# Gate logits of a mixture layer taken from the inputs and the attention rows, scaled and shifted afterwards, with no transposes of the normalised rows in the loop

## The chip, the cores and the metric

The kernel runs on one core of a Trainium2 chip. The metric is the device time of one execution in microseconds (us); lower is better. The engines are named as the profile names them: PE is TensorE's matmul, PEld its weight load, DVE is VectorE, ACT is ScalarE, POOL is GpSimd, SP is SyncE, which issues most of the DMAs.

## The reference, cut to what matters

Eight sequences of 2048 rows of 256 channels pass through an attention with 64 landmarks per head (16 heads), a layer normalisation, and a mixture of eight experts of which two serve each row; a second layer normalisation ends it.

```python
attn = landmark_attention(x)                  # [8, 2048, 256], divided by its own sums
h    = x + (attn @ Wo.T + bo)
x1   = (h - mean(h)) / sqrt(var(h) + 1e-5)    # per row
...
gate_logits = x1 @ Wg.T + bg                  # eight logits per row
topk_vals, topk_idx = top_k(gate_logits, 2)
gate_w = softmax(topk_vals)
out = sum over the two chosen experts e of gate_w[e] * (x1 @ We[e].T + be[e])
y   = layernorm(x1 + out)
```

## The kernel before

The 16384 rows go through three stages. The first, up to some 565 us, makes the keys' and the values' sums and inverts the landmark matrices. The second is the loop that the change touches: 32 chunks of 512 rows (`CH`), each of four tiles of 128 rows (`TPC`), four chunks to a sequence (the code calls a sequence a batch). The third runs 156 tiles of 128 rows through their pair of experts; its first 28 tiles stand inside the last turns of the loop (`EARLY`).

Nothing schedules the loop but the order in which the program writes its steps, engine by engine: each engine runs its own queue in order and waits on semaphores where a step needs another engine. One turn `p` works on several chunks at once: chunk n = p+5 gets its queries, q = p+3 its distances and exponentials, q-1 its denominators and its attention product, a = p+2 its division by the denominators, c = p+1 its output projection, residual and normalisation, and p itself its gate.

The steps of a turn that the change and the prediction name are these.

- PE: `denominators(q-1, 0)` (L1827), `query_dists(q, 0)` (L1791, L1794), `denominators(q-1, 1)`, `attention(q-1, 0)` (L1842), `x1_transposes(p)` (L1871: eight transposes of the normalised rows into banks 0 and 1), `output_projection(c)` (L349 to L351 and L1859, into the same two banks), `attention(q-1, 1)`, `gate_logits(p)` (L1885), `logit_transpose(p)` (L1894), `query_dists(q, 1)`, `queries(n, 0)`, `ranks(p)` (L1903, L1905: how many rows before this one chose the same pair), `queries(n, 1)`. Where a new sequence begins, `z_transposes` (L1801) and `landmark_solve` (L1811) stand ahead of `ranks`.
- DVE: a clamp of the exponentials in four pieces (L1234), `residual(c)` (L1277, two halves), `row_stats(c)` (L1285, L1289), `gates_begin(p)` and `choices(p)` (L1298 to L1318: bias, the two largest logits, which pair it is), `normalise_rows(c)` (L1453, half of the rows; ACT does the others, L893), `gates_end(p)` (L1328 to L1336), `find_places(p)` (L1344 to L1352: where each row goes), `normalise(a)` (L1266: attention times the inverse sums, two halves), `queries_lo(n)` (L1027), `invert_denominators(a+1)` (L1256, L1258), and at a new sequence `landmark_values` (L1243 to L1247) and `landmarks_of_batch` (L1225, L1226).
- ACT: `attn_hi(a)` (L879) rounds the divided attention, `x1_copy(p+1)` (L902) moves the transposes out of banks 0 and 1, then exponentials (L862) and copies of the attention (L872), `query_hi` (L886), `save_logits` (L912), `gate_exp` (L920).
- POOL: `split_lo` (L634), `ln1` (L624 to L627: scale and shift of the normalisation), the scatters of finished rows (L655), and `attn_lo(a)` (L641), the low part of the divided attention; `output_projection` of the next turn needs it.
- SP: stores and spreads the inverse sums (L478, L488), loads x for the queries (L495) and for the residual (L502).

The tile `attn` holds the divided attention and is the place to which the inverse sums are spread first, so one buffer serves both.

## Time and profile before

| | |
|---|---|
| three timed runs | 1587.82, 1586.33 and 1578.73 us, median 1586.33 |
| profiled execution, its own time | 1580.57 us |
| its span, first to last instruction | 1578.8 us |
| busy share of the span | PE 84%, DVE 70%, ACT 61%, POOL 36% |
| granted TensorE clock, mean | 0.952 of full speed |

The shares are means over stages with different limits. Durations below come from the profiled execution, so sums are made against its 1580.57 us; it lies 0.4% under the median of the three timed runs.

### The profile page before, as it was taken

How to read it: one execution, taken by the hardware profiler on the slowest of the kernel's cores; microseconds unless marked ns; L12 is line 12 of the kernel's file. 1: busy time of each engine (PE TensorE's matmuls, PEld its weight loads, DVE VectorE, ACT ScalarE, POOL GpSimd, SP SyncE). 2: the span in 40 equal slices, each digit the busy share in tenths (PEclk: the TensorE clock that was granted, in tenths of full speed). 3: DMA queues.
4: the chain of work that ended last, by engine and by line, in shares of the span. 5: the costliest groups of instructions: out<-in, count | busy, mean ns of one | idle time of the engine just before them, and what ended most of it. 6: DMA issues, size and time to landing. Idle time of an engine off the chain costs nothing.

```text
span 1578.8 us, 46516 instructions
## 1 busy us (share of the span) xinstructions
PE 1328.1 (84%) x17920; PEld 1077.0 (68%) x17920; DVE 1106.1 (70%) x3374; ACT 968.7 (61%) x1713; POOL 568.1 (36%) x588
## 2 busy tenths in 40 slices
PE   4798899998998978888888888888876768999894
PEld 3577787887887855655556565655644668888894
DVE  4498873588974366878787777787776656666673
ACT  2466666676775557676767676767653335555564
POOL 2000000000000003565656555555554345666666
PEclk9799999999999999999999999999997879999997
DMA  3888888786779552253333333333324135554442
GB/s 111 143 177 155 186 188 162 165 185 147 175 186 175 126 182 78 102 206 118 120 111 123 110 123 110 121 111 125 108 81 138 58 95 163 169 156 140 137 135 76
DMA packets 178796, 216.16 MB, mean 137 GB/s; under 512 B 59026, under 2 KB 117140, under 8 KB 177684
## 3 DMA queue, kind: packets, MB, share of 16 engines
q1 hardware_dynamic: 164756, 175.15, 44.2%
q0 software_dynamic: 13824, 38.03, 6.7%
q8 instruction: 148, 2.42, 0.7%
q14 instruction: 68, 0.56, 0.1%
HBM read 107.47 MB, written 53.86 MB: 102 GB/s over the span
## 4 chain that ended last, share of the span: by engine, by line
PE 49%; DVE 28%; issue 11%; SPq 4%; DMA 3%; ACT 3%; POOL 1%; DVEq 0%; POOLq 0%; ACTq 0%
PE bank L349 10%; PE bank L351 9%; PE bank L350 9%; PE bank L1681 3%; PE bank L1697 3%; DVE phi L1234 3%; PE bank L1682 2%; PE bank L1917 2%; DVE st L1285 2%; DVE phi L1081 2%; PE bank L1827 2%; PE bank L1871 2%; DVE inversion L1109 2%; PE bank L1842 2%; PE bank L1708 1%
## 5 line engine op out<-in xcount | busy, mean ns | idle before, releaser
L634 POOL TENSOR_TENSOR xl<-x_raw,xh 128x512 fp32r<-128x512 f32 x60 | 78.9, 1336 | 673.6 <-ACT xh L886 673.6
L862 ACT ACTIVATE phi<-bank,nlt,invt 128x512 f32<-128x512 f32 x256 | 185.2, 785 | 54.0 <-PE bank L1794 51.9
L739 ACT ACTIVATE phi<-bank,invt 128x512 f32<-128x512 f32 x256 | 163.0, 685 | 85.8 <-PE bank L1682 85.3
L655 POOL DMA_INDIRECT rows_dram<-x,place_i x128 | 143.0, 1117 | 136.3 <-DVE place_i L1352 103.3
L673 POOL DMA_INDIRECT out<-phi,tile_to x156 | 152.7, 979 | 51.2 <-issue 36.8
L1681 PE MATMUL bank<-l_hh,k_hl 128*128 128x256 f32 x512 | 147.4, 318 | 22.9 <-DVE l_lo L1073 10.9
L1081 DVE TENSOR_SCALAR phi<-phi,phi_max,phi_min 128x1024 f32<-128x1024 f32 x128 | 103.7, 810 | 85.8 <-ACT phi L739 85.5
L945 ACT ACTIVATE phi<-bank,tile_g 128x256 f32<-128x256 f32 x156 | 69.0, 474 | 131.5 <-PE bank L351 86.0
L1234 DVE TENSOR_SCALAR phi<-phi,phi_max,phi_min 128x1024 f32<-128x1024 f32 x128 | 105.5, 826 | 62.4 <-ACT phi L862 62.3
L1476 DVE SCALAR_TENSOR_TENSOR phi<-bank,tile_g,phi 128x256 f32<-128x256 f32 x156 | 70.4, 478 | 97.4 <-ACT phi L945 68.8
L1682 PE MATMUL bank<-l_lo,k_ha 128*128 128x256 f32 x512 | 133.7, 292 | 0.0
L1681 PEld LDWEIGHTS bank<-l_hh,k_hl 128*128 128x128 f32 x512 | 101.3, 198 | 38.8 <-issue 17.2
L349 PE MATMUL bank<-xh,wh 128*128 128x512 f32 x260 | 113.4, 436 | 15.1 <-issue 7.6
L350 PE MATMUL bank<-xh,wl 128*128 128x512 f32 x260 | 105.8, 407 | 0.0
L351 PE MATMUL bank<-xl,wh 128*128 128x512 f32 x260 | 105.6, 406 | 0.0
L1682 PEld LDWEIGHTS bank<-l_lo,k_ha 128*128 128x128 f32 x512 | 102.6, 200 | 0.0
L641 POOL TENSOR_TENSOR attn_l<-attn,attn_h 128x512 fp32r<-128x512 f32 x64 | 93.3, 1477 | 25.6 <-ACT attn_h L879 25.6
L349 PE MATMUL bank<-weh,kh 128*128 x320 | 96.7, 302 | 6.2 <-issue 4.6
L1827 PEld LDWEIGHTS bank<-phi,y_cur 128*32 128x32 f32 x2048 | 54.1, 112 | 68.7 <-DVE phi L1234 35.9
L1697 PE MATMUL bank<-phi,v_aug 128*32 128x64 f32 x4096 | 86.3, 225 | 14.5 <-DVE phi L1081 11.5
L350 PE MATMUL bank<-weh,kl 128*128 x320 | 93.3, 292 | 4.5 <-issue 4.4
L349 PE MATMUL bank<-wh,attn_h 128*128 128x256 f32 x256 | 74.5, 291 | 26.8 <-issue 26.8
(274 smaller groups left out, 4112.3 us busy)
## 6 DMA issues: line engine op xcount, KB each, us to landing
x_raw<-in_xT SPq DMA_DIRECT2D x64, 512.0 KB, 4.6
tile_in<-rows_dram SPq DMA_DIRECT2D x156, 130.0 KB
x_tok<-in_x SPq DMA_DIRECT2D x32, 512.0 KB, 5.0
attn<-den_dram SPq DMA_DIRECT2D x64, 256.0 KB
k_hl<-attn_h SPq DMA_DIRECT2D x32, 256.0 KB
k_ha<-attn_h SPq DMA_DIRECT2D x32, 256.0 KB
k_hl<-attn_l SPq DMA_DIRECT2D x32, 256.0 KB
k_ha<-key_aug SPq DMA_DIRECT2D x128, 64.0 KB, 3.2
```

What stands on the lines that cost most here:

```text
L349: nc.tensor.matmul(outp, ah, bh, start=first, stop=False)
L350: nc.tensor.matmul(outp, al, bh, start=False, stop=False)
L351: return nc.tensor.matmul(outp, ah, bl, start=False, stop=last)
L655: nc.gpsimd.indirect_dma_start(out=rows_dram, out_offset=bass.IndirectOffsetOnAxis(ap=place_i[:, p % 2, t:t + 1].bitcast(u32), axis=0), in ...
L673: nc.gpsimd.indirect_dma_start(out=out, out_offset=bass.IndirectOffsetOnAxis(ap=tile_to[:, t:t + 1].bitcast(u32), axis=0), in_=mixed[m % O ...
L739: nc.scalar.activation(phi[:, n], bank[6 + s][:], ACT.Exp, scale=invt[:]).then_inc(exp_done, 1)
L862: nc.scalar.activation(phi[:, i], bank[4 + i % 4][:], ACT.Exp, bias=nlt[:, c // CPB, i:i + 1], scale=invt[:]).then_inc(qexp_done, 1)
L1081: V.tensor_scalar(tile, tile, phi_max[:], phi_min[:], ALU.min, ALU.max).then_inc(phi_ready, 1)
L1234: V.tensor_scalar(two, two, phi_max[:], phi_min[:], ALU.min, ALU.max).then_inc(qphi_ready, 2)
L1681: mm(dst, k_hl[at][:, g, tok], wide(hh), start=True, stop=False)
L1682: last = mm(dst, k_ha[at][:, g, tok], wide(lo), start=False, stop=True)
L1697: last = mm(bank[5][32 * j:32 * j + 32, g * NL:(g + 1) * NL], v_aug[at][:, t, head, :], phi[:, 2 * t + s, hs * NL:(hs + 1) * NL], start=(f ...
```

## The change

The normalisation of a row is a scale and a shift: x1 = h·rs + nm, with rs and nm per row. So x1 @ Wg.T = rs·(h @ Wg.T) + nm·(sum of Wg over the channels), and h @ Wg.T = x @ Wg.T + attn @ (Wg·Wo).T + Wg·bo. The changed kernel computes Wg·Wo, the sums of Wg and Wg·bo once (`gate_weights` on PE, `gate_constants` on DVE, in turn p = -4). In the loop, `gate_logits(c)` multiplies x, loaded with its channels on the partitions into the tile `x_T` (512 KB per chunk, `load_gate_x`), and the divided attention `attn`, one turn earlier than before and ahead of `output_projection(c)`. `x1_transposes` and `x1_copy` are gone. `logit_transpose` becomes a product with a selection of 32 columns and stands behind `queries(n, 0)`; `ranks(p)` stands ahead of `queries(n, 0)` and uses bank 3 instead of bank 2. DVE reads the logits in `gates_read(c)`, behind `find_places(p)`; scaling, shifting, `gates_begin(p)` and `choices(p)` come in the next turn, at its start. POOL computes the shift nm·sum(Wg) + bg at the end of `ln1`. ACT takes `gate_exp` earlier. SP spreads the inverse sums of a chunk only when `gate_logits` of the chunk before has read `attn`. In the first turns SP also loads Wo and bo by rows for `gate_weights`.

```diff
                 sp.wait_ge(inv_stored, 16 * (c + 1))
+                sp.wait_ge(logits_done, c)
...
+            def load_gate_x(c):
...
+                sp.wait_ge(logits_done, c)
+                sp.dma_start(x_T[:], xT_v[:, :, c * CH:(c + 1) * CH]).then_inc(xT_loaded, 16)
...
+            sp.dma_start(gate_in, gate_rows.rearrange("(k p) n -> p k n", p=P)).then_inc(gate_loaded, 16)
...
                 spread_inverses(a + 1)
+                load_gate_x(a + 1)
...
                 layernorm_coefs(mv1, ve1, rs1, nt1, nm1, slice(0, TPC)).then_inc(ln1_coef, 1)
+                pool.wait_ge(gate_set, 1)
+                pool.wait_ge(ln1_coef, c + 1)
+                own.then(nc.gpsimd.tensor_tensor(gate_shift[:], rep(wg_sum[:], 1, TPC), rep(nm1[:], 2, E), ALU.mult))
+                nc.gpsimd.tensor_tensor(gate_shift[:], gate_shift[:], rep(bg_sb[:], 1, TPC), ALU.add).then_inc(shift_ready, 1)
...
-                x1_copy(p + 1, 0)
-                x1_copy(p + 1, 1)
                 q_exps(q + 1, range(0, 2))
                 save_attention(q, 0)
                 q_exps(q + 1, range(2, 4))
+                gate_exp(p + 1)
                 if n > 0:
                     query_hi(n + 1, 1)
-                save_logits(p + 1)
+                save_logits(c + 1)
                 save_attention(q, 1)
                 q_exps(q + 1, range(4, 6))
-                gate_exp(p + 1)
...
+            def gates_read(c):
...
+                dve.wait_ge(gate_done, c + 1)
+                logit = bank[2][:, GATES:GATES + TPC * E].rearrange("p (t e) -> p t e", t=TPC)
+                V.tensor_tensor(lg[:], logit, rep(bo_gate[:], 1, TPC), ALU.add).then_inc(gate_read, 1)
             def gates_begin(p):
...
                 dve.wait_ge(gate_read, p + 1)
+                dve.wait_ge(shift_ready, p + 1)
+                own.then(V.tensor_tensor(lg[:], lg[:], rep(rs1[:], 2, E), ALU.mult))
+                own.then(V.tensor_tensor(lg[:], lg[:], gate_shift[:], ALU.add))
...
                 n, q, a, c = p + 5, p + 3, p + 2, p + 1
+                gates_begin(p)
+                choices(p)
                 q_clamp(q, range(0, 2))
                 residual(c, c % X1)
                 row_stats(c, c % X1)
-                gates_begin(p)
-                choices(p)
+                q_clamp(q, range(2, 4))
+                gates_end(p)
+                find_places(p)
+                gates_read(c)
                 normalise_rows(c, c % X1)
-                q_clamp(q, range(2, 4))
...
-                gates_end(p)
-                find_places(p)
                 q_clamp(q, range(4, 6))
                 normalise(a, 0)
...
                     pe.wait_ge(attn_saved, 2 * CPB * b - 2)
+                    pe.wait_ge(ranks_read, CPB * (b - 1) + 1)
...
                 pe.wait_ge(qphi_ready, PAIRS * c + 4 * half + 4)
-                if c >= 3:
-                    pe.wait_ge(ranks_read, c - 2)
-                else:
-                    pe.wait_ge(den_read, c)
+                pe.wait_ge(den_read, c)
+                if c >= 2:
+                    pe.wait_ge(gate_read, c - 1)
...
                 pe.wait_ge(attnl_ready, 2 * (p + 1))
-                pe.wait_ge(x1c_ready, 2 * p)
...
+            def gate_weights():
...
+                for i, left in enumerate(lefts):
+                    for k in range(KC):
+                        last = mm(bank[2][:, E * i:E * (i + 1)], left(k), wg_raw[:, k], start=(k == 0), stop=(k == KC - 1))
...
+            def gate_logits(c):
...
+                pe.wait_ge(xT_loaded, 16 * (c + 1))
+                pe.wait_ge(attn_ready, 2 * (c + 1))
+                pe.wait_ge(logits_saved, c)
+                pe.wait_ge(den_read, min(c + 2, NCH))
+                for i, (weights, values) in enumerate(((wg_s, x_T), (wgo, attn))):
+                    for k in range(KC):
+                        for t in range(TPC):
+                            last = mm(bank[2][32 * t:32 * t + 32, 0:P], weights[:, k], values[:, k, t * P:(t + 1) * P],
+                                      start=(i + k == 0), stop=(i + k == KC))
...
                 pe.wait_ge(chosen_ready, p + 1)
-                rank = bank[2][:, RANKS:RANKS + (TPC + 1) * COMBOS]
+                pe.wait_ge(attn_saved, min(2 * (p + 3), 2 * NCH))
+                rank = bank[3][:, 0:(TPC + 1) * COMBOS]
...
                 attention(q - 1, 0)
-                x1_transposes(p, 0)
-                x1_transposes(p, 1)
...
+                gate_logits(c)
                 output_projection(c, 0)
                 output_projection(c, 1)
                 attention(q - 1, 1)
-                gate_logits(p)
-                logit_transpose(p)
                 query_dists(q, 1)
+                ranks(p)
                 queries(n, 0)
                 if begins_batch(q + 1):
                     z_transposes((q + 1) // CPB)
                 if begins_batch(q + 1):
                     landmark_solve((q + 1) // CPB)
-                ranks(p)
+                logit_transpose(c)
                 queries(n, 1)
```

DVE at the start of a turn in the middle of the loop, from the inverse sums to the statistics, before (lg holds the logits, gd the difference of the two largest, x_1 the rows of a chunk):

```order
L1258 RECIPROCAL den_inv<-den_inv 128x128 [waits den_read]
L1234 TENSOR_SCALAR phi<-phi,phi_max,phi_min 128x1024 [waits qexp_done]
L1277 TENSOR_TENSOR x_1<-bank,x_tok 128x256 [waits wo_done,scattered1,xt_loaded]
...
L1289 BN_AGGR mv<-st 128x2 [waits dve_step]
L1289 BN_AGGR mv<-st 128x2 x3
L1298 TENSOR_TENSOR lg<-bank,bg_sb 128x32 [waits gate_done]
L1302 MAX m<-lg 128x8 [waits gate_read]
...
L1318 TENSOR_TENSOR marks<-cst,code 128x112 [waits dve_step]
L1453 TENSOR_SCALAR x_1<-x_1,rs,nm 128x256 [waits ln1_coef]
```

And now:

```order
L1269 RECIPROCAL den_inv<-den_inv 128x128 [waits den_read]
...
L1317 TENSOR_TENSOR lg<-lg,rs 128x32 [waits shift_ready,gate_read]
L1318 TENSOR_TENSOR lg<-lg,gate_shift 128x32 [waits dve_step]
L1321 MAX m<-lg 128x8 [waits dve_step]
...
L1337 TENSOR_TENSOR marks<-cst,code 128x112 [waits dve_step]
L1245 TENSOR_SCALAR phi<-phi,phi_max,phi_min 128x1024 [waits qexp_done]
L1288 TENSOR_TENSOR x_1<-bank,x_tok 128x256 [waits wo_done,scattered1,xt_loaded]
```

The logits, the maxima and the marks have moved from behind the statistics to a place ahead of the clamp and the residual, and the first of them waits for POOL's shift and for the read of the turn before.

DVE behind the places of the rows, before:

```order
L1352 CAST place_i<-place 128x4 [waits scattered1,dve_step]
L1234 TENSOR_SCALAR phi<-phi,phi_max,phi_min 128x1024 [waits qexp_done]
L1266 TENSOR_TENSOR attn<-attn_raw,attn 128x512 [waits inv_spread,attn_saved]
```

And now:

```order
L1371 CAST place_i<-place 128x4 [waits scattered1,dve_step]
L1309 TENSOR_TENSOR lg<-bank,bo_gate 128x32 [waits gate_done]
L1480 TENSOR_SCALAR x_1<-x_1,rs,nm 128x256 [waits ln1_coef]
L1480 TENSOR_SCALAR x_1<-x_1,rs,nm 128x256
L1245 TENSOR_SCALAR phi<-phi,phi_max,phi_min 128x1024 [waits qexp_done]
L1277 TENSOR_TENSOR attn<-attn_raw,attn 128x512 [waits inv_spread,attn_saved]
```

The read of the logits, which waits for PE's `logit_transpose`, and the scaling of the rows have come between the places and the last clamps.

PE from the first attention half to the output projection, before (x_2 the normalised rows, x_T their transposes, cst the identity and the constants):

```order
L1842 MATMUL bank<-phi,y_cur 32x512 [waits attn_saved,y_ready,qphi_ready]
L1842 MATMUL bank<-phi,y_cur 32x512 x3
L1871 MATMUL bank<-cst,x_2 128x128 [waits ql_done,x1_ready0]
L1871 MATMUL bank<-cst,x_2 128x128 x3
L1871 MATMUL bank<-cst,x_2 128x128 [waits ql_done,x1_ready1]
L1871 MATMUL bank<-cst,x_2 128x128 x3
```

And now:

```order
L1875 MATMUL bank<-phi,y_cur 32x512 [waits attn_saved,ranks_read,y_ready,qphi_ready]
L1875 MATMUL bank<-phi,y_cur 32x512 x3
L1915 MATMUL bank<-x_T,wg_s 32x128 [waits logits_saved,den_read,attn_ready,xT_loaded]
L1915 MATMUL bank<-x_T,wg_s 32x128 x7
L1915 MATMUL bank<-attn,wgo 32x128 x8
L355 MATMUL bank<-wh,attn_h 128x256 [waits bo_ready,ql_done,attnl_ready]
```

Sixteen narrow products for the gate have taken the place of the eight transposes, and the projection behind them no longer waits for ACT's copies.

## Rows read from the trace of the kernel before

**Rows 1.** The page: shares of the chain of waits, and gigabytes per second by slice.

```profile
PE 49%; DVE 28%; issue 11%; SPq 4%; DMA 3%; ACT 3%; POOL 1%; DVEq 0%; POOLq 0%; ACTq 0%
GB/s 111 143 177 155 186 188 162 165 185 147 175 186 175 126 182 78 102 206 118 120 111 123 110 123 110 121 111 125 108 81 138 58 95 163 169 156 140 137 135 76
```

**Rows 2.** Engines by stretch: busy us (instructions), then TensorE clock, DMA share, GB/s.

```profile
900.00:1000.00 100.00, 86.61 (x1026) 59.09 (x1021) 79.80 (x310) 69.53 (x120) 59.67 (x62) 1.00 0.37 116
```

**Rows 3.** Chain of waits, its long pieces over the execution: start, us, what.

```profile
657.38 1.42 DVE st L1285 x4
...
699.86 14.10 DMA rows_dram<-x,place_i
...
1145.13 1.42 DVE st L1285 x4
...
1254.78 2.48 issue
```

**Rows 4.** Chain of waits inside one chunk (same columns).

```profile
845.61 1.07 PE bank L1871 x8
...
847.52 0.36 PE bank L349
...
851.09 0.77 DVE x L1277 x2
...
862.56 1.08 PE bank L1827 x32
```

**Rows 5.** DVE in order of time: start, us, instructions, [idle before, ended by].

```profile
853.72 0.16 DVE L1298 TENSOR_TENSOR lg<-bank,bg_sb 128x32 f32<-128x32 f32 x1
...
854.03 0.37 DVE L1302 MAX8 m<-lg 128x8 f32<-128x8 f32 x4
...
856.20 0.73 DVE L1453 TENSOR_SCALAR x<-x,rs,nm 128x256 f32<-128x256 f32 x2
...
861.10 0.68 DVE L1266 TENSOR_TENSOR attn<-attn_raw,attn 128x512 f32<-128x512 f32 x1
...
867.83 0.81 DVE L1234 TENSOR_SCALAR phi<-phi,phi_max,phi_min 128x1024 f32<-128x1024 f32 x1 [2.21 <-ACT phi L862]
...
870.04 0.76 DVE L1277 TENSOR_TENSOR x<-bank,x_tok 128x256 f32<-128x256 f32 x2 [0.74 <-PE bank L1859]
```

**Rows 6.** PE, POOL and ACT in order of time, same chunk.

```profile
856.92 0.48 PE L349 MATMUL bank<-xh,wh 128*128 128x512 f32 x1
...
859.28 1.08 PE L1827 MATMUL bank<-phi,y_cur 128*32 128x128 f32 x32 [0.72 <-issue]
...
862.53 2.95 POOL L641 TENSOR_TENSOR attn_l<-attn,attn_h 128x512 fp32r<-128x512 f32 x2 [0.52 <-ACT attn_h L879]
...
865.30 1.08 ACT L902 ACTIVATE x_T<-bank 128x512 f32<-128x512 f32 x2 [1.53 <-PE bank L1871]
...
870.82 0.62 PE L1885 MATMUL bank<-x_T,wg_s 128*32 128x128 f32 x16
```

**Rows 7.** In order of time where a sequence begins: DVE's extra work, PE's.

```profile
726.77 0.27 DVE L1243 TENSOR_TENSOR y_bias<-bv_sb,bank 64x128 f32<-64x128 f32 x1
...
728.20 1.41 DVE L1027 SCALAR_TENSOR_TENSOR wl<-bank,bq_sb,wh 128x512 fp32r<-128x512 f32 x2
...
730.98 0.41 DVE L1226 TENSOR_TENSOR lm_l<-l2l,cst 128x256 fp32r<-128x256 f32 x1
...
875.35 0.60 PE L1801 MATMUL bank<-cst,zt 128*64 128x128 f32 x4
...
876.72 1.12 PE L1811 MATMUL bank<-zk,winv_sb 64*64 64x32 f32 x32 [0.77 <-issue]
```

**Rows 8.** The page's groups: two subtractions of one form on POOL, busy, mean ns, idle before.

```profile
L634 POOL TENSOR_TENSOR xl<-x_raw,xh 128x512 fp32r<-128x512 f32 x60 | 78.9, 1336 | 673.6 <-ACT xh L886 673.6
...
L641 POOL TENSOR_TENSOR attn_l<-attn,attn_h 128x512 fp32r<-128x512 f32 x64 | 93.3, 1477 | 25.6 <-ACT attn_h L879 25.6
```

**Rows 9.** DMA issues: KB each, us from issue to landing.

```profile
x_raw<-in_xT SPq DMA_DIRECT2D x64, 512.0 KB, 4.6
```

More of the change, by code:

```diff
@@ L256, in program @@
             sem("den_done"), sem("den_read"), sem("inv_ready"), sem("inv_stored"), sem("inv_spread"), sem("out_done"), sem("attn_ready"), sem("attnh_ready"), sem("attnl_ready"))
[L257 removed]
+        wo_done, h_done, ln1_stats, ln1_coef, x1_ready, bo_ready = (
             sem("wo_done"), sem("h_done"), sem("ln1_stats"), sem("ln1_coef"),
[L259 removed]
+            [sem(f"x1_ready{i}") for i in range(2)], sem("bo_ready"))
         logits_done, logits_saved, gate_done, gate_read, gd_ready, ge_ready = (
@@ L1427, in shared_base, with gate_constants @@
                 V.tensor_scalar(column, column, 1.0, None, ALU.add).then_inc(base_taken, 1)
+            def gate_constants():
+                own.then(V.memset(wgo[:], 0.0))
+                dve.wait_ge(gate_products, 1)
+                V.tensor_copy(wgo[:, :, 0:E], bank[2][:, 0:KC * E].rearrange("p (k e) -> p k e", k=KC))
+                V.tensor_copy(wg_sum[:], bank[2][:, KC * E:(KC + 1) * E])
+                V.tensor_copy(bo_gate[:], bank[2][:, (KC + 1) * E:(KC + 2) * E]).then_inc(gate_set, 1)
             def own_identity(k):
@@ L1840, in attention @@
                 pe.wait_ge(attn_saved, 2 * c + half)
+                if c >= 3 and half == 0:
+                    pe.wait_ge(ranks_read, c - 2)
                 for j in range(4):
@@ L1874, in gate_logits @@
-            def gate_logits(p):
-                if absent(p):
-                    return
-                pe.wait_ge(x1c_ready, 2 * (p + 1))
-                if absent(p + 2):
-                    pe.wait_ge(ranks_read, p)
-                else:
-                    pe.wait_ge(den_read, p + 3)
-                for k in range(KC):
-                    for t in range(TPC):
-                        last = mm(bank[2][32 * t:32 * t + 32, 0:P], wg_s[:, k], x1_T[:, k, t * P:(t + 1) * P],
-                                  start=(k == 0), stop=(k == KC - 1))
-                last.then_inc(logits_done, 1)
@@ L1889, in logit_transpose @@
-            def logit_transpose(p):
-                if absent(p):
-                    return
-                pe.wait_ge(logits_saved, p + 1)
-                nc.tensor.transpose(bank[2][:, P:2 * P], logit_rows[:], ident).then_inc(gate_done, 1)
+            def gate_weights():
+                pe.wait_ge(gate_loaded, 16)
+                pe.wait_ge(bo_ready, 1)
+                lefts = [lambda k, s=s: gate_in[:, k, s * P:(s + 1) * P] for s in range(KC)] + [
+                    lambda k: raw(ones_r[:]), lambda k: gate_in[:, k, D:D + P]]
+                for i, left in enumerate(lefts):
+                    for k in range(KC):
+                        last = mm(bank[2][:, E * i:E * (i + 1)], left(k), wg_raw[:, k], start=(k == 0), stop=(k == KC - 1))
+                last.then_inc(gate_products, 1)
@@ L1896, in ranks, with logit_transpose @@
+            def logit_transpose(c):
+                if absent(c):
+                    return
+                pe.wait_ge(logits_saved, c + 1)
+                mm(bank[2][:, GATES:GATES + TPC * E], logit_rows[:], cst[:, C_SEL:C_SEL + TPC * E], start=True, stop=True).then_inc(gate_done, 1)
             def ranks(p):
@@ L2026, in shape_constants @@
     c[:, C_PART] = part
+    for t in range(TPC):
+        c[:, C_SEL + E * t:C_SEL + E * (t + 1)] = part[:, None] == 32 * t + np.arange(E)
     c[:, C_PAIR:C_PAIR + 2] = part[:, None] // HD % 2 == np.arange(2)
```

58 lines of the change are left out of this document (29 added, 29 removed).

## The prediction

> **What bounds the kernel now.** I read the page's chain of waits first, then the stretches, then the middle of the loop in order of time. The chain lies half on PE and over a quarter on DVE [rows 1]: no one engine carries it. In the middle of the loop PE is busy 87% and DVE 80% of the time at full clock, and the DMA engines a little over a third [rows 2]. So the loop is a ring of waits, and what counts is how long one turn of the ring is. The statistics of chunk 2 begin at 657.38 and those of chunk 27 at 1145.13 [rows 3]: 487.75 us for 25 chunks, 19.51 each. An ordinary one takes 870.04 - 851.09 = 18.95 us, from one second half of the residual to the next [rows 4, 5]. Seven of the 25 are longer: six with a new sequence (p = 4, 8, ... 24) and one in which a scatter needs 14.10 us [rows 3]. The other 18 take 341.1, so these seven average 20.95.
>
> The ring itself [rows 4]: DVE works without a pause from 851.09 to 862.5, through residual, statistics, gate, places, clamps and the division of the attention. Its last clamp releases PE at 862.56 for the second denominators. PE goes on through attention and the transposes (1.07 us) to the output projection, whose end releases the next residual. Between transposes and projection PE waits: the projection at 847.52 follows neither the transposes' end nor POOL's low part, which ends at 865.48 in the next chunk, but ACT's copy out of the two banks, which ends at 865.30 + 1.08 = 866.38 [rows 6]. Meanwhile DVE has 2.21 us with nothing to do ahead of the first clamp and 0.74 ahead of the second half of the residual [rows 5]: 16.0 us of its 18.95 are work.
>
> **The change, part by part.** *The gate moves into DVE's idle time.* Logits, maxima, choice and marks take from 853.72 to 856.20, 2.48 us [rows 5], in the unbroken stretch that PE waits for. They go to the start of the turn, where DVE is idle for 2.21 us. What comes back into the stretch is the read of the logits, and two small steps, scale and shift, come with the gate. No row shows these; the same 128x32 addition costs 0.16 us by itself and 0.31 to the next instruction, which has to wait for its result [rows 5]. I take 0.2 each, bounds 0.16 and 0.31, since the read has nobody waiting behind it. So the stretch from residual to division, 861.10 - 851.09 = 10.0, becomes 10.0 - 2.5 + 0.2 = 7.7, and DVE's work per chunk 16.0 + 0.4 = 16.4, bounds 16.3 and 16.6.
>
> *Transposes and copies go.* PE loses 1.07 us and the wait for ACT. In their place come the gate's products, now ahead of the projection: 0.62 for the eight that exist [rows 6], and as many again on the attention, 0.4 to 0.62. They read x, loaded early, and the attention of the last turn, so the one thing they wait for is DVE's read of the denominators just before. PE's 86.61 us per 100 [rows 2] are 16.9 per chunk, sequence starts included; minus 1.07, plus 0.5, it has 16.3. It stays behind DVE, but only just.
>
> *What is late next.* The projection now waits for POOL's low part. From the division at 861.10 to POOL's end at 865.48 are 4.4 us, from the projection's start to the next residual 851.09 - 847.52 = 3.6 [rows 4 to 6]. With the 7.7 and 0.1 for the hand-overs this ring takes 15.8. So three loops follow each other closely: 15.8 round POOL, 16.3 on PE, 16.4 on DVE. I take 16.6 for an ordinary chunk: DVE's own work and 0.2 of waits, because queues that full do wait for each other now and then. Saved: 18.95 - 16.6 = 2.35.
>
> *The new waits.* DVE's read of the logits waits for PE's `logit_transpose`, which now stands behind second attention half, distances, ranks and half the queries. PE reached the second half of the queries 856.92 - 851.09 = 5.8 us after the projection [rows 4, 6], with the old gate products (0.62) and about 0.5 of waits for them on the way: now 4.7. DVE needs 2.63 to the gate's old place and, of the 4.90 from 856.20 to the division, all but a scaling of rows (0.73) and a clamp (0.81) [rows 5]: 6.0. The wait is covered by 1.3 us. Behind that read stand the last clamps and the division, and PE's first denominators wait for it as they did for the ranks (0.72 us [rows 6]). At a new sequence the cover fails: landmark transposes and solve lie ahead of `logit_transpose` on PE, 875.35 to 877.84 = 2.5 us [rows 7], plus some 0.3 because they now wait for the ranks to be read; DVE loses 1.5. It also has its landmark work, 728.20 - 726.77 = 1.4 and two of 0.4 [rows 7], less an overlap of 0.1, which the idle time no longer hides. That chunk takes 16.6 + 2.1 + 1.5 = 20.2 and saves 0.8. The chunk with the slow scatter depends on one long DMA, whose place does not move: I give it the same 0.8.
>
> *The moved DMAs.* The x load adds 512 KB per chunk. Its like lands in 4.6 us [rows 9], and most of a chunk lies between its issue and its use: nothing, unless DMAs crowd (rival C). Spreading the inverse sums waits for the gate's products too; these take 1.2 us on PE while the sums are still inverted and stored by a DMA: nothing. In SP's queue the x loads stand behind it; they wait for POOL's `split_lo` anyway. ACT's earlier `gate_exp` stands behind four exponentials, and its difference is made ahead of the first clamp: nothing.
>
> *POOL's two steps* for the shift stand ahead of two scatters and the low part. Their price lies between the 0.16 of DVE's own 128x32 step [rows 5] and the 1.34 of POOL's 128x512 [rows 8]; a sixteenth of the columns puts it near the first, and I take 0.35 each with its gap. The low part would then be free to start 0.1 to 0.3 later than DVE and ACT are ready: inside my 0.2.
>
> Here a row speaks against the change. POOL's low part takes 1477 ns, where the same form takes 1336 in `split_lo` [rows 8]; the first runs beside DVE's division, which reads two tiles. The Trainium skill (SBUF — State Buffer, "Who interferes with whom") says that such a DVE instruction, or one in a two-port mode, locks out a POOL instruction that reads SBUF for its whole length. The row agrees in sign, with 0.14 us. By that rule each shift step could be held by a whole clamp, which lies beside them in the new order. It gives the first rival.
>
> **Ends of the loop.** After chunk 27 the gate of the last chunk no longer waits 2.48 us [rows 3] for products that are now made a turn earlier, and three more turns lose transposes and copies, 847.52 - 845.61 = 1.9 each [rows 4]. Against that the tile plan in turn 26 no longer finds DVE's 2.95 us of idle time; I charge half, 1.5. 2.5 + 5.7 - 1.5 makes 7, bounds 0 (the turns wait for something else) and 11 (an uncharged plan, 8.2, and an ordinary saving more). At the start some 390 KB more are loaded, 2 us at about 200 GB/s [rows 1], and two fuller turns gain as much: 0, bounds -2 and 3.
>
> **The sum.** 18 x 2.35 = 42, 7 x 0.8 = 6, ends 7: 55 us. From 1580.57 that is 1525.6; the profiled execution lies 5.8 below the median of the timed runs, so against the median I forecast 1531.
>
> **Rivals.**
>
> *A, POOL becomes the ring.* POOL's subtraction already takes 0.14 us longer beside DVE's division. If each shift step is held for a clamp (0.81 [rows 5]), the low part comes 1.6 us late, the ring takes 15.8 + 0.2 + 1.6 = 17.6 and an ordinary chunk saves 1.35; sequence starts nothing, ends 4: 28 us, 1558. For it: the longer mean [rows 8]; against it: POOL is busy 60% [rows 2] and has waited 0.52 for ACT ahead of the low part [rows 6].
>
> *B, the read of the logits becomes the wait.* If ranks, which now wait for ACT's copy of the second attention half, hold PE by 2.8 us, the cover of 1.3 is gone and DVE stands 1.5 in each chunk: 18.1, saved 0.85 x 18 + ends 4 = 19, 1567. Against it: half the distances, sixteen products in the program's order, lies on PE between that product and the ranks, and ACT's copy is one instruction.
>
> *C, slower: the DMA engines become the bound.* A chunk moves 116 GB/s x 19.51 us = 2.26 MB [rows 2, 3], and 0.52 more now. In 17.6 us, the mean of the forecast, that is 158 GB/s. If they gave no more than the loop's 116, a chunk would take 24.0 us and the kernel 25 x 4.5 = 113 longer, 1699. It decides from 2.78 / 19.51 = 143 GB/s downwards. Against it: the same engines move 186 to 206 GB/s in other slices [rows 1], and are a third busy here.
>
> **How the numbers follow.** Forecast 0.60, A 0.20, B 0.12, C 0.08. The range must hold eight in ten: low end with DVE at 16.3 and no waits, 18 x 2.65 + 7 x 1.5 + 14 = 72, or 1509 from the profiled time; high end rival A at 1558, with 2 us to spare. B and C are left out. A kernel like this can be told from no change from about 1%, 16 us. Forecast, A and a third of B lie beyond that: faster 0.84, the rest of B 0.08, slower 0.08.
>
> **What would show it.** Right: no idle of DVE ahead of the first clamp, residuals some 16.6 us apart, the projection starting as POOL's low part ends, DVE waiting at the read of the logits only where a sequence begins, for 1 to 2 us, some 155 to 160 GB/s in the loop. Wrong: DVE idle above 1 us per chunk, which then names the wait that took over; the projection waiting for a low part that starts long after ACT's rounding (A); an idle at every read of the logits (B); x landing late, PE waiting at the gate's products (C). The forecast falls with an ordinary chunk above 17.6 us.

## The result, and the profile after

The changed kernel takes 1545.31 us (median of 10 runs, 1539.87 to 1555.72) where the kernel before took 1583.7 (10 runs beside it): ratio 0.9772, 95% interval 0.9743 to 0.98. It is faster by some 38 us; 55 were forecast. The profiled execution falls from 1580.57 to 1547.94 us, its span from 1578.8 to 1546.2.

The page of the changed kernel, the shares of the chain and the gigabytes per second by slice, against [rows 1]:

```profile
PE 55%; DVE 23%; issue 9%; SPq 5%; DMA 3%; ACT 3%; POOL 1%; another core or an unknown queue 1%; DVEq 0%; POOLq 0%; ACTq 0%
GB/s 111 144 173 165 191 191 160 145 180 160 168 162 202 129 220 71 117 157 229 162 145 161 163 166 141 153 136 160 148 114 172 66 108 169 171 154 132 138 132 68
```

Engines by stretch in the middle of the loop, columns as in [rows 2]:

```profile
900.00:1000.00 100.00, 92.66 (x1145) 64.25 (x1145) 88.91 (x347) 69.95 (x119) 68.61 (x81) 0.98 0.52 165
1000.00:1100.00 100.00, 90.10 (x1140) 62.45 (x1130) 84.38 (x336) 66.25 (x113) 64.90 (x74) 0.97 0.45 141
```

VectorE was busy 79.80 of 100 us and is busy 88.91; the ring is tighter, and the DMA engines gave 165 GB/s when asked. Now VectorE in order of time, one ordinary turn and then the turn in which a sequence begins (the answer to [rows 5]; L1245 is the clamp, L1309 the read of the logits, L1277 the division, L1288 the residual, L1296 the statistics):

```profile
627.32 1.41 DVE L1296 BATCH_NORM_STATS2 st<-x 128x6 f32<-128x256 f32 x4
...
664.23 1.40 DVE L1296 BATCH_NORM_STATS2 st<-x 128x6 f32<-128x256 f32 x4
...
845.54 0.76 DVE L1288 TENSOR_TENSOR x<-bank,x_tok 128x256 f32<-128x256 f32 x2 [0.19 <-PE bank L1890]
...
851.74 0.18 DVE L1309 TENSOR_TENSOR lg<-bank,bo_gate 128x32 f32<-128x32 f32 x1
...
853.36 0.67 DVE L1277 TENSOR_TENSOR attn<-attn_raw,attn 128x512 f32<-128x512 f32 x1
...
860.38 0.81 DVE L1245 TENSOR_SCALAR phi<-phi,phi_max,phi_min 128x1024 f32<-128x1024 f32 x1
861.15 1.42 DVE L1288 TENSOR_TENSOR x<-bank,x_tok 128x256 f32<-128x256 f32 x4
...
868.19 0.17 DVE L1371 CAST place_i<-place 128x4 int32<-128x4 f32 x1
871.36 0.19 DVE L1309 TENSOR_TENSOR lg<-bank,bo_gate 128x32 f32<-128x32 f32 x1 [3.00 <-PE bank L1924]
...
1119.81 1.41 DVE L1296 BATCH_NORM_STATS2 st<-x 128x6 f32<-128x256 f32 x4
```

The 2.21 us ahead of the first clamp [rows 5] are gone: the clamp at 860.38 follows without a pause. In the ordinary turn nothing waits at the read of the logits. In the turn of a new sequence VectorE stands there for 3.00 us.

The statistics of chunk 2 and chunk 27 begin at 664.23 and 1119.81, so the account is this (before: [rows 3]; the 18 ordinary chunks and the seven long ones as in the prediction):

| stretch | before | after | moved | forecast |
|---|---|---|---|---|
| up to chunk 2 | 657.4 | 664.2 | +6.9 | 0 |
| 18 ordinary chunks, each | 18.95 | 16.68 | -40.9 | -42 |
| 7 long chunks, each | 20.95 | 22.20 | +8.7 | -6 |
| after chunk 27 | 433.7 | 426.4 | -7.3 | -7 |
| sum | | | -32.6 | -55 |

Two of the four terms came out as forecast; the other two, a sequence's first chunk and the start of the loop, lost 15.6 where 6 were to be won.

What stands around that wait: PE, then the clock, in the same turn of the changed kernel (PE against [rows 7]: L1832 landmark transposes, L1842 solve, L1924 logit transpose).

```profile
866.13 0.39 PE L357 MATMUL bank<-xl,wh 128*128 128x512 f32 x1
867.16 0.60 PE L1832 MATMUL bank<-cst,zt 128*64 128x128 f32 x4 [0.65 <-DVEq L1364]
868.53 1.12 PE L1842 MATMUL bank<-zk,winv_sb 64*64 64x32 f32 x32 [0.77 <-ACT zk L864]
869.59 0.41 PE L1924 MATMUL bank<-cst,logit_rows 128*128 128x32 f32 x2
...
872.25 1.78 PE L1858 MATMUL bank<-phi,y_cur 128*32 128x128 f32 x32
```

The chain of waits has the logit transpose with the time to VectorE's start, and the windows show the granted clock (last but two columns):

```profile
869.65 1.68 PE bank L1924 x2
```

```profile
868.00:870.00 2.00, 1.47 (x35) 1.46 (x36) 0.33 (x2) 2.00 (x4) 1.27 (x2) 1.00 0.91 307
870.00:872.00 2.00, 2.00 (x6) 1.30 (x5) 0.64 (x3) 1.85 (x4) 0.75 (x1) 0.58 0.41 147
872.00:874.00 2.00, 2.00 (x37) 1.40 (x36) 2.00 (x4) 1.64 (x3) 0.00 (x0) 0.56 0.03 8
```

The logit transpose stands behind the landmark steps, which wait for VectorE to read the ranks (0.65) and for ACT's copy (0.77). After these two gaps the granted clock averages 0.58 and 0.56 over 4 us, near the lower of its two levels (1.2 GHz, 0.5). VectorE goes on only 1.68 us after the transpose began, and the next denominators take 1.78 us where they take 1.08 at full clock.

The lower clock is not what makes the wait, though. The last of the six sequence starts has the same steps, gaps of 0.73 and 0.77 us and the same wait of 3.00 us, at full clock (PE, VectorE, and the window behind the gaps):

```profile
1087.09 0.60 PE L1832 MATMUL bank<-cst,zt 128*64 128x128 f32 x4 [0.73 <-DVEq L1364]
1088.46 1.12 PE L1842 MATMUL bank<-zk,winv_sb 64*64 64x32 f32 x32 [0.77 <-ACT zk L864]
1089.51 0.41 PE L1924 MATMUL bank<-cst,logit_rows 128*128 128x32 f32 x2
...
1091.69 1.08 PE L1858 MATMUL bank<-phi,y_cur 128*32 128x128 f32 x32 [0.29 <-issue]
```

```profile
1091.29 0.19 DVE L1309 TENSOR_TENSOR lg<-bank,bo_gate 128x32 f32<-128x32 f32 x1 [3.00 <-PE bank L1924]
```

```profile
1090.00:1092.00 2.00, 1.71 (x18) 1.13 (x21) 0.71 (x3) 2.00 (x5) 0.67 (x1) 1.00 0.39 136
```

Over the six starts the clock falls in three and stays full in three; the wait is 2.98 to 3.26 us in all of them. From the start of the solve to VectorE's read there are 2.81 to 2.85 us in five and 3.09 in one, at either clock.

Finally POOL in an ordinary chunk (the answer to [rows 6, 8]) and PE where the projection begins (L1915 gate products, L355 projection, L1890 its end):

```profile
833.84 0.24 POOL L668 TENSOR_TENSOR gate_shift<-wg_sum,nm 128x32 f32<-128x32 f32 x1
834.16 0.26 POOL L669 TENSOR_TENSOR gate_shift<-gate_shift,bg_sb 128x32 f32<-128x32 f32 x1
...
837.93 2.81 POOL L659 TENSOR_TENSOR attn_l<-attn,attn_h 128x512 fp32r<-128x512 f32 x2 [0.68 <-ACT attn_h L901]
```

```profile
840.50 0.62 PE L1915 MATMUL bank<-x_T,wg_s 128*32 128x128 f32 x16
840.94 0.62 PE L1915 MATMUL bank<-attn,wgo 128*32 128x128 f32 x16
841.49 0.39 PE L355 MATMUL bank<-wh,attn_h 128*128 128x256 f32 x1
```

POOL's low part ends at 840.74 and the projection begins at 841.49, when the gate products are through. So it is PE's own work, not POOL, that comes last there. It is so in 31 of the 32 chunks; in chunk 1 PE waits 0.55 us for POOL.

### The profile page after: what moved, and what is told of

The parts are those of the page before. It is cut to its first block, busy times and chain, and to the rows that moved or that the text cites. A ratio compares the mean times of both kernels' runs of the same rounds, so it can differ in the third digit from the quotient of the medians.

```text
span 1546.2 us, 47322 instructions
## 1 busy us (share of the span) xinstructions
PE 1326.4 (86%) x18224; PEld 1079.1 (70%) x18224; DVE 1123.9 (73%) x3442; ACT 934.9 (60%) x1649; POOL 586.9 (38%) x652
## 4 chain that ended last, share of the span: by engine, by line
PE 55%; DVE 23%; issue 9%; SPq 5%; DMA 3%; ACT 3%; POOL 1%; another core or an unknown queue 1%; DVEq 0%; POOLq 0%; ACTq 0%
PE bank L355 10%; PE bank L357 9%; PE bank L356 9%; PE bank L1858 3%; PE bank L1711 3%; PE bank L1727 2%; PE bank L1824 2%; PE bank L1821 2%; PE bank L1948 2%; DVE phi L1092 2%; PE bank L1875 2%; DVE phi L1245 2%; PE bank L1712 2%; DVE inversion L1120 2%; PE bank L1915 1%
## 5 line engine op out<-in xcount | busy, mean ns | idle before, releaser
L1711 PE MATMUL bank<-l_hh,k_hl 128*128 128x256 f32 x512 | 143.9, 313 | 23.4 <-DVE l_lo L1084 10.9
L1092 DVE TENSOR_SCALAR phi<-phi,phi_max,phi_min 128x1024 f32<-128x1024 f32 x128 | 103.6, 810 | 80.9 <-ACT phi L761 80.7
L677 POOL DMA_INDIRECT rows_dram<-x,place_i x128 | 129.0, 1008 | 44.1 <-issue 24.7
L1712 PE MATMUL bank<-l_lo,k_ha 128*128 128x256 f32 x512 | 130.3, 287 | 0.0
L355 PE MATMUL bank<-xh,wh 128*128 128x512 f32 x260 | 115.1, 443 | 14.9 <-issue 7.4
L1245 DVE TENSOR_SCALAR phi<-phi,phi_max,phi_min 128x1024 f32<-128x1024 f32 x128 | 110.7, 866 | 3.3 <-ACT phi L884 3.3
L659 POOL TENSOR_TENSOR attn_l<-attn,attn_h 128x512 fp32r<-128x512 f32 x64 | 90.9, 1441 | 50.6 <-ACT attn_h L901 50.6
L1858 PEld LDWEIGHTS bank<-phi,y_cur 128*32 128x32 f32 x2048 | 57.5, 117 | 64.0 <-issue 49.2
L355 PE MATMUL bank<-weh,kh 128*128 x320 | 97.5, 305 | 2.5 <-issue 1.7
L1858 PE MATMUL bank<-phi,y_cur 128*32 128x128 f32 x2048 | 75.5, 292 | 26.2 <-issue 24.9
```

The source lines that it names most:

```text
L355: nc.tensor.matmul(outp, ah, bh, start=first, stop=False)
L677: nc.gpsimd.indirect_dma_start(out=rows_dram, out_offset=bass.IndirectOffsetOnAxis(ap=place_i[:, p % 2, t:t + 1].bitcast(u32), axis=0), in ...
L1092: V.tensor_scalar(tile, tile, phi_max[:], phi_min[:], ALU.min, ALU.max).then_inc(phi_ready, 1)
L1245: V.tensor_scalar(two, two, phi_max[:], phi_min[:], ALU.min, ALU.max).then_inc(qphi_ready, 2)
L1711: mm(dst, k_hl[at][:, g, tok], wide(hh), start=True, stop=False)
L1712: last = mm(dst, k_ha[at][:, g, tok], wide(lo), start=False, stop=True)
```

## The experiments

For all traces the same three numbers are read: the mean period of 15 ordinary chunks between chunks 6 and 26 (starts of the first row statistics), the mean of the six sequence starts, and the time from VectorE's first instruction of the loop's stage to its first statistics. Ratios are to the kernel before, run beside each. The runs stood on three chips, on which the kernel before took 1571.11 to 1586.16 us, so ratios compare and times do not. The three numbers come from one profiled execution of each kernel.

| run | ratio, 95% interval | ordinary | sequence start | start |
|---|---|---|---|---|
| before | 1 | 18.95 | 21.07 | 53.9 |
| changed kernel | 0.9772 (0.9743 to 0.98) | 16.73 | 22.44 | 60.0 |
| logits read first | 0.9684 (0.9621 to 0.9748) | 16.54 | 19.37 | 58.2 |
| and ranks in the old bank | 0.9608 (0.9566 to 0.965) | 16.55 | 18.61 | 61.4 |
| weights later | 0.9749 (0.9705 to 0.9793) | 16.69 | 22.10 | 56.0 |
| all three | 0.9533 (0.9497 to 0.957) | 16.47 | 18.77 | 56.5 |
| choices behind the statistics | 1.0925 (1.0872 to 1.0978) | 23.7 | 27.8 | 60.1 |
| the same, exponential too | 1.0059 (1.0041 to 1.0076) | 18.18 | 24.16 | 60.3 |
| short matmuls, ahead | 1.0135 (1.0088 to 1.0181) | 19.40 | 22.73 | 62.5 |
| long ones, behind | 0.9801 (0.9748 to 0.9855) | 16.80 | 22.11 | 52.1 |
| long ones, ahead | 0.9897 (0.9849 to 0.9945) | 17.83 | 21.32 | 58.5 |
| short ones, behind | 0.9781 (0.9734 to 0.9828) | 16.76 | 22.03 | 59.8 |

**The sequence start: the logits read first.**

```diff
                 queries(n, 0)
+                logit_transpose(c)
                 if begins_batch(q + 1):
                     z_transposes((q + 1) // CPB)
...
                     landmark_solve((q + 1) // CPB)
-                logit_transpose(c)
                 queries(n, 1)
```

> TensorE's logit transpose is issued ahead of the landmark transposes and the landmark solve; nothing else is moved, so ordinary turns keep their order. Theory (at a sequence start VectorE's read of the logits waits for a transpose that is queued behind two landmark steps, which wait for the places and for ScalarE's copy): the wait of 3.0 us at that read (six of them 16.8 us, one 3.3) goes, the sequence-start chunks fall from 22.2 to about 19.4 us, ordinary ones stay at 16.7, and the time falls by 17 to 20 us to about 1526. Rival (the landmark steps themselves, with TensorE at its lower clock behind them, set these chunks): the wait moves to the next thing TensorE delivers, the chunks stay above 21.5 and the time above 1540.

1531.77 us, 13.5 under the changed kernel where 17 to 20 were expected, and the two ratio intervals just overlap; the trace is clearer. The six chunks fall from 22.44 to 19.37, 18 us together, and the ordinary ones hardly move. PE in a sequence turn of this kernel:

```profile
860.12 0.30 PE L1924 MATMUL bank<-cst,logit_rows 128*128 128x32 f32 x2
860.89 0.60 PE L1832 MATMUL bank<-cst,zt 128*64 128x128 f32 x4 [0.47 <-DVEq L1364]
862.26 1.12 PE L1842 MATMUL bank<-zk,winv_sb 64*64 64x32 f32 x32 [0.77 <-ACT zk L864]
864.90 1.08 PE L1858 MATMUL bank<-phi,y_cur 128*32 128x128 f32 x32
```

PE's two gaps are still there, but VectorE, which reads the logits at 862.00, no longer waits for them. The denominators take 1.08 us here, as they do in three of the six turns of the changed kernel. The rival (the landmark steps set the chunk) falls. One of the six, chunk 6, stays at 22.2: in its turn TensorE's granted clock is 0.50 from 722 to 728 us, and VectorE waits 0.91 us for the spread of the inverse sums and 2.80 for the denominators. What brings this about was not tried.

**The gaps themselves: ranks back in the old bank.** With the ranks in the logits' bank the landmark transposes need not wait for the places. The run also changes the order: the logit transpose ahead of the ranks, the landmark transposes ahead of the first query product.

```diff
                 query_dists(q, 1)
+                logit_transpose(c)
                 ranks(p)
-                queries(n, 0)
                 if begins_batch(q + 1):
                     z_transposes((q + 1) // CPB)
+                queries(n, 0)
                 if begins_batch(q + 1):
                     landmark_solve((q + 1) // CPB)
-                logit_transpose(c)
...
-                rank = bank[3][:, 0:(TPC + 1) * COMBOS]
+                rank = bank[2][:, RANKS:RANKS + (TPC + 1) * COMBOS]
...
-                    pe.wait_ge(ranks_read, CPB * (b - 1) + 1)
```

> The ranks are back in the bank of the logits, so that the landmark steps no longer wait for the places; TensorE's order is logit transpose, ranks, landmark transposes, first query product, landmark solve. Theory (what is left of a sequence-start chunk above an ordinary one is TensorE's two gaps there, 0.65 us for the places and 0.77 us for ScalarE's copy, and its lower clock behind them): these chunks fall from 18.9 to about 17.6 us and the time from 1532 to about 1522. Rival (what is left is VectorE's landmark work, 1.4 and 0.8 us, which has to be done in that chunk in any order): they stay at 18.9, and the time within 4 us of 1532.

Both gaps of PE are gone from its trace. The sequence starts go from 19.37 to 18.61, but over half of that is chunk 6 alone, from 22.23 to 19.40; the other five go from 18.80 to 18.45, which is nearer the rival (18.9) than the theory (17.6). What is left above an ordinary chunk, 2.1 us, has the size of VectorE's landmark work [rows 7] as the prediction had charged it; that it is this work was not tried apart. The ratio is 0.9608 against 0.9684 without the change, with intervals that overlap; that is some 12 us, of which the trace shows 5 between chunks 2 and 27.

**The start: the gate's weights one turn later.**

```diff
-            sp.dma_start(gate_in, ...).then_inc(gate_loaded, 16)
...
                 load_weights(p)
+                if p == -6:
+                    sp.dma_start(gate_in, ...).then_inc(gate_loaded, 16)
...
-                if p == -4:
+                if p == -3:
                     gate_weights()
```

`gate_constants()` moves from -4 to -3 as well.

> The load of the gate's rows is issued behind the loads of the expert weights, and the products of the gate's weights and the copies of them are made one turn later; nothing else is moved. Theory (the loop starts 6.9 us late because TensorE stands 2.7 us for that load and 3.6 us for the products, in front of the first queries): the first row statistics come 4 to 5 us earlier than 627.3, and the time falls by 4 to 5 us to about 1541. Rival (the start goes by VectorE's additions to the expert weights and by the bytes in front of them, which are the same): the first statistics stay within 1 us of 627.3 and so does the time of 1545.

PE in the changed kernel, and then in this one:

```profile
573.74 1.88 PE L1901 MATMUL bank<-wg_raw,x_T 128*128 128x8 f32 x8 [2.73 <-DMA x_T<-in_gate_rows]
575.47 1.00 PE L1901 MATMUL bank<-wg_raw,ones_r 128*128 128x8 f32 x4
576.33 1.00 PE L1901 MATMUL bank<-wg_raw,x_T 128*128 128x8 f32 x4
```

```profile
584.23 1.06 PE L1902 MATMUL bank<-wg_raw,x_T 128*128 128x8 f32 x8
585.14 0.59 PE L1902 MATMUL bank<-wg_raw,ones_r 128*128 128x8 f32 x4
585.59 0.59 PE L1902 MATMUL bank<-wg_raw,x_T 128*128 128x8 f32 x4
```

The wait is gone, and the products take 1.95 us at a granted clock of 1.00, in place of 3.59 at 0.50. The first statistics come 4.0 us sooner after the start of the stage (56.0 against 60.0), and at 624.1 against 627.3, a little less than expected. The timed 1542.73 agrees but does not show it: its interval overlaps that of the changed kernel. The early load isn't always that dear: over the nine profiled executions that have it PE waited 0.44 to 3.25 us for it, and the start took 58.2 to 62.5, but 52.1 in one (long matmuls behind the projection, a wait of 1.61). The two with the later load took 56.0 and 56.5. So the direction is likely, and the size is not settled.

**All three together**, the fastest version.

> The kernel with the ranks back in the bank of the logits and the early logit transpose, and with the gate's weights prepared one turn later. Theory (the two losses are in different stretches and add): 3 us under the kernel without the later weights, and the first row statistics at 624 us. Rival (the first chunk's lead is given back at the first sequence start): no difference between the two.

1499.53 us (1494.3 to 1509.7), ratio 0.9533; without the later weights it was 0.9608, and the start is 4.9 us shorter (56.5 against 61.4). The first statistics came at 632.7 and not at 624 in its profile, as this execution entered the stage at 576 us, 7 to 12 later than the others did. The timed gain of the later weights, 8.7 us where 3 were expected, is not shown: the two ratio intervals overlap, and the profiled execution is no shorter than the one without them (1509.70 against 1507.56 us). The gain over the changed kernel is shown, as 0.957 lies well under 0.9743. Engines by stretch in this kernel, over most of the loop:

```profile
640.00:1100.00 460.00, 440.26 (x5575) 307.63 (x5568) 426.12 (x1690) 334.43 (x570) 323.31 (x370) 1.00 0.53 168
```

VectorE is busy for 426.12 of 460 us, TensorE for 440.26.

**What made the ordinary chunk shorter.** First undo: the choices behind the row statistics on VectorE, the ranks behind the first query product on PE. `gates_scale` holds the scale and the shift alone, which stay ahead.

```diff
-                gates_begin(p)
-                choices(p)
+                gates_scale(p)
                 q_clamp(q, range(0, 2))
                 residual(c, c % X1)
                 row_stats(c, c % X1)
+                gates_begin(p)
+                choices(p)
...
-                ranks(p)
                 queries(n, 0)
+                ranks(p)
```

> The changed kernel with the choices back behind the row statistics on VectorE (the scale and shift alone stay ahead of the first clamp) and the ranks behind the first query product on TensorE; the transposes and copies of the rows stay out. Theory (the gain of an ordinary chunk is the reordered VectorE, whose choices fill the wait ahead of the first clamp): a wait of about 2 us ahead of the first clamp is back, ordinary chunks go from 16.7 to 18 us or more, and the time to 1575 or more. Rival (the gain is the work taken from TensorE and ScalarE): ordinary chunks stay at 17.1 or less and the time under 1560.

1728.26 us, 23.7 us a chunk: far more than the theory asked, so another cost is in it. Its waits, from 700 to 1000 us (total, times, longest):

```profile
POOL xl L652 <- ACT xh L908: 87.5, 12, 8.1
...
ACT ge L933 <- DVE gd L1328: 52.1, 12, 4.9
```

ACT stands 4.3 us a chunk at `gate_exp`, an exponential of four columns, and behind it in ACT's queue is the copy of the next query rows, for which POOL and then PE wait. So this run does not decide between the two. The second undo moves the exponential back as well:

```diff
-                gate_exp(p + 1)
                 if n > 0:
                     query_hi(n + 1, 1)
...
                 q_exps(q + 1, range(4, 6))
+                gate_exp(p + 1)
```

> As the run with the choices behind the row statistics, but ScalarE's exponential of the gates is also back behind the sixth exponential of the queries, so that nothing on ScalarE waits for VectorE's choices any more; the transposes and copies of the rows stay out. Theory (of the 24 us a chunk that the earlier run took, some 5 were ScalarE held at that exponential with the next query's copy queued behind it, and what remains is the place of the choices on VectorE): ordinary chunks at 18 to 19 us, the time 1575 to 1610. Rival (VectorE's place is worth nothing by itself): ordinary chunks under 17.1 and under 1560. Second rival (the place of the exponential did nothing): 23.8 us again.

18.18 us a chunk, as the theory had it, and ratio 1.0059: the whole gain is gone. VectorE in one turn of it:

```profile
854.35 0.81 DVE L1245 TENSOR_SCALAR phi<-phi,phi_max,phi_min 128x1024 f32<-128x1024 f32 x1 [0.57 <-ACT phi L884]
856.63 1.43 DVE L1288 TENSOR_TENSOR x<-bank,x_tok 128x256 f32<-128x256 f32 x4 [1.46 <-PE bank L1896]
```

Its pauses are back, less ahead of the clamp than forecast (0.57, not 2) and more ahead of the residual (1.46). Of the 2.2 us that an ordinary chunk won, the order is worth 18.18 - 16.73 = 1.45: the places of the choices, the ranks and the exponential together, which were not tried apart. The remaining 0.77 belongs to the rest of the change, of which the transposes and copies are a part; no run puts them back.

**Does TensorE set the chunk now?** Four runs add about 0.9 us of matmuls that are made twice: short ones (32 rows of 128 columns) or long ones (512 columns), ahead of the projection or behind it. First the gate logits, short and ahead:

```diff
+                for again in range(2):
-                for i, (weights, values) in enumerate(((wg_s, x_T), (wgo, attn))):
+                    for i, (weights, values) in enumerate(((wg_s, x_T), (wgo, attn))):
```

> The changed kernel with the 32 matmuls of the gate logits made twice into the same place. Theory (TensorE sets the ordinary chunk after the change; it is busy 92.7 of 100 us at a granted clock of 0.98): the chunk grows by what the 32 matmuls take, about 1.0 us, and the time by 28 to 32 us to about 1575. Rival (the chain through VectorE sets it, and TensorE's idle 7%, 1.1 us a chunk, takes the matmuls in): under 0.3 us a chunk and under 8 us in all, 1553 or less.

2.67 us a chunk for 0.87 us of work: more than either theory allows. PE, from the added half on, and VectorE's residual in the same chunk:

```profile
920.65 0.65 PE L1916 MATMUL bank<-x_T,wg_s 128*32 128x128 f32 x16
921.09 0.65 PE L1916 MATMUL bank<-attn,wgo 128*32 128x128 f32 x16
922.32 0.36 PE L355 MATMUL bank<-wh,attn_h 128*128 128x256 f32 x1 [0.58 <-issue]
923.04 0.28 PE L356 MATMUL bank<-wh,attn_l 128*128 128x256 f32 x1 [0.37 <-issue]
923.79 0.37 PE L357 MATMUL bank<-wl,attn_h 128*128 128x256 f32 x1 [0.47 <-issue]
...
925.58 0.76 DVE L1288 TENSOR_TENSOR x<-bank,x_tok 128x256 f32<-128x256 f32 x2 [1.61 <-PE bank L1890]
```

Behind the doubled products PE pauses three times, 1.42 us, for nothing that the profile names, and VectorE waits 1.61. From 700 to 1000 us such pauses at the gate products and the projection add up to 17.4 us, about 1.1 a chunk, against 0.9 us in the changed kernel. With the 0.87 of work they make 2.0 of the 2.67; the rest is not accounted for. Then the second half of the attention product, long and behind:

```diff
-                for j in range(4):
+                for j in [0, 1, 2, 3] * (1 + half):
                     last = mm(bank[3][32 * j:32 * j + 32, :], y_cur
```

> The changed kernel with the second half of the attention product made twice into the same place: 0.90 us more of TensorE in each chunk, like the doubled gate logits (0.87 us), but in 4 matmuls of 512 columns where those were 32 of 128. Theory (TensorE sets the chunk, and the doubled logits cost 2.6 us a chunk because the engine ran dry of instructions behind so many short ones): 0.9 us a chunk, about 1572. Rival (any work added to TensorE is paid 2.5 times, whatever its form, since the chain back through VectorE is delayed too): 2 us or more a chunk, 1600 or more.

0.07 us a chunk: neither number. PE has room behind the projection. Place and form had both been changed, so two more runs fill the square: the first half of the attention twice, `* (2 - half)` in the same line (long, ahead), and the second half once more in four pieces of 128 columns (short, behind):

```diff
+                if half:
+                    for t in range(TPC):
+                        for j in range(4):
+                            mm(bank[3][32 * j:32 * j + 32, t * P:(t + 1) * P], ...)
```

> The changed kernel with the first half of the attention product, which stands right ahead of the gate logits and so ahead of the projection, made twice into the same place: 0.9 us more of TensorE in each chunk, in long matmuls. So far 0.87 us in short matmuls ahead of the projection cost 2.7 us a chunk, and 0.88 us in long ones behind it 0.07 us. Theory (the place decides whether work is paid, since VectorE's sums of the projection's rows follow with no slack but 0.2 us, and the short form adds stalls to it): about 0.7 us a chunk, 1565 to 1570. First rival (the place alone: anything ahead of the projection is paid threefold): 2.5 us a chunk, 1600. Second rival (the form alone): under 0.2 us a chunk, under 1552.

> The changed kernel with the second half of the attention product, behind the projection, made once more ahead of itself in pieces of 128 columns: as many short matmuls as the doubled gate logits had, in the place where the long ones cost nothing. Theory (the place decides, the form adds stalls that TensorE's idle time there takes in part): 0.1 to 1 us a chunk, 1547 to 1570. Rival (the form alone: the engine runs dry behind short matmuls wherever they stand): 2 us or more a chunk, 1595 or more.

| added to an ordinary chunk | ahead of the projection | behind it |
|---|---|---|
| long matmuls | 1.10 | 0.07 |
| short matmuls | 2.67 | 0.03 |

Place decides whether work is paid at all, and both pure rivals fall; the two numbers behind the projection are no larger than the scatter of such a mean, about 0.1. Ahead of it the form counts too. VectorE's waits for the projection from 700 to 1000 us are 14.0 us in 22 for the long ones ahead and 2.4 in 4 for those behind (in the changed kernel 1.4 in 5, with the short ones ahead 30.1 in 24):

```profile
DVE x L1288 <- PE bank L1890: 14.0, 22, 0.8
```

```profile
DVE x L1288 <- PE bank L1890: 2.4, 4, 0.8
```

Unnamed pauses belong to the short form but not to it alone: with the long ones ahead they are 6.6 us from 700 to 1000 us, about 0.4 a chunk. With the short ones behind, none follows the added records. These are 32 in a row, however, where the doubled gate products make 64; whether 64 in a row behind the projection would cost anything was not tried.

## Why the prediction was right, and where it failed

- *Ordinary chunk, forecast 16.6:* 16.68. The mechanism was right in the main: VectorE's pauses of 2.21 and 0.74 us are gone but for 0.19, and undoing the order brings pauses of 0.57 and 1.46 back and costs 1.45 of the 2.2 us. The stretch from residual to division is 853.36 - 845.54 = 7.8 us (forecast 7.7), the gate products 841.49 - 840.50 = 1.0 (1.1).
- *"Projection starting as POOL's low part ends":* missed by 0.75 us here and by 0.28 to 0.95 in the ordinary turns. The gate products end last. The prediction compared PE's whole work per chunk (16.3) with VectorE's (16.4); the runs show that the whole is not what counts: 0.9 us behind the projection are nearly free, ahead of it they cost 1.1.
- *Sequence starts, forecast 20.2, the step that failed:* the six took 22.44. The wait at the read of the logits was charged with 1.5 us and is 3.0 (2.98 to 3.26 in the six). The order of the queue was seen, its cost mis-sized: the landmark transposes stand 0.65 us for the places, where 0.3 was taken, and the logit transpose, counted at nothing, releases VectorE 1.7 us after its start. The lower clock, which no step had, stretches the next denominators by 0.7 in this turn, but the wait is as long in the three turns at full clock. Why the release comes so late stays open. Reading the logits first brings 3.1 a chunk. Most of what is left of the miss is one chunk of 25.49, in which ScalarE stood 5.2 us for something that the profile does not name; the other five average 21.8. The seventh long chunk, with the slow scatter, took 20.77 where it had taken 20.25.
- *Start of the loop, forecast 0:* lost 6.9. The 390 KB were costed as bytes among others, but PE waits for them 2.73 us, and the 16 small products take 3.59 at the lower clock. Made a turn later, 4.0 came back in one execution; some 1.5 of the loss had arisen before the stage, whose first instruction came at 567.28 against 565.75, and the rest is not accounted for.
- *After chunk 27, forecast 7:* 7.3, in part by luck. From the statistics of chunk 27 to those of chunk 31 it is 88.96 before and 82.55 after: 6.4 won, where three turns less the plan were to bring 4.2. Behind them 0.9 is won, where the wait ahead of the last gate was to bring 2.5. No run tried this stretch.
- *Rival A, POOL held by clamps:* the two steps take 0.24 and 0.26 us, and the low part's mean over the page is 1441 ns, less than the 1477 of [rows 8]. By the rule quoted there from the Trainium skill (SBUF — State Buffer, "Who interferes with whom") a step could have been held for a whole clamp of 0.81. The trace does not put this to the test: in 31 of the 32 turns the two steps run beside small steps of VectorE, most of them in `find_places`, and take 0.24 to 0.27 us; in the first turn, beside the scaling of the rows (L1480), the first of them takes 0.40. So the rival's condition hardly arose.
- *Rival B, a wait in each chunk:* only at sequence starts. *Rival C, DMA engines:* 159 GB/s from 640 to 1100 us at a DMA share of 0.49, with the chunk at 16.7 us; they are not the bound.
- The signs held but for the projection's and the size of the wait at a sequence start. The 159 GB/s lie within the 155 to 160 expected; the 141 of one stretch above belong to the one with the chunk of 25.5 us.

## What to carry to other kernels

In a tight ring, price work by its place and not by the engine's busy share: the same 0.9 us of long matmuls cost 1.1 ahead of the product that the next engine waits for, and 0.07 behind it. When a read is moved, list what its producer has queued ahead of it in the rare turns too, with the waits of those steps; moving one small instruction of TensorE past them was worth about 14 us here by the medians, 18 by the six chunks of the traces. And moving a step on one engine means moving its partner on the other: an exponential of four columns in the wrong place of ACT's queue cost 5.5 us a chunk.

## What the runs showed of the hardware

- Behind the same landmark steps of one kernel TensorE's granted clock fell to 0.58 and 0.56 over 4 us after gaps of 0.65 and 0.77 us, and stayed at 1.00 after gaps of 0.73 and 0.77. It fell at three of six sequence starts. The sizes of the two gaps do not tell them apart, and the cause was not tried.
- 64 short records in a row were followed by 1.42 us of pauses that the profile gives to nothing, and from 700 to 1000 us such pauses took 17.4 us; with long matmuls for the same time in the same place they took 6.6, in the unchanged order 0.9. The cause of the pauses stays open.
